# Modulation vector inside the scan, with a reordered VectorE step

## The edit

`ada_phase` and its barrier are dropped. The weights are loaded in 8 pieces, during the scan, into the buffer of the transposed x, which by then has been written out and turned into the drive. In steps 16 to 39 TensorE makes one 128x128 float32 product behind the last product of each stage; these steps are written out, and the loop over the steps is split in two around them. ScalarE adds the bias, one block in each of the steps 40 to 63. VectorE's order in the step is changed: in stage 0 `mix` comes from one instruction out of `net` and `slope`, with the factor of the slope moved into the cube; `known` of stage 0 moves to stage 1, that of stage 2 to the start of that stage; in stage 3 one instruction goes and the clip of `p` stands ahead of the two scan instructions; the wait for `mix` stands behind that for the products.

```diff
+ADA_AT, ADA_PER, ADA_SLOTS = 16, 3, 4
...
+        ada_bank = ps("ada_bank")
+        ada = sb("ada", [P, ADA, B], F32)
+        ada_bias = sb("ada_bias", [P, ADA], F32)
+        ada_w = [xT[:, i, 0:ADA_PER, :].rearrange("p b t -> p (b t)").rearrange("p (k n) -> p k n", k=C) for i in range(ADA_SLOTS)]
...
-            sp.dma_start(x_dram, xT[:, :, :, :]).then_inc(s_out, 16)
-            sp.wait_ge(s_w, 3)
-            sp.dma_start(cond_dram, condT[:, :, :]).then_inc(s_out, 16)
+            sp.dma_start(x_dram, xT[:, :, :, :]).then_inc(s_x_out, 16)
+            with nc.allow_non_contiguous_dma(reason="3072 bias values, once"):
+                sp.dma_start(ada_bias[:, :], io["L0_cond2_ada_b"].rearrange("(m p) -> p m", p=P)).then_inc(s_ada_bias, 16)
+
+            ada_w_view = io["L0_cond2_ada_w"].rearrange("(c p) n -> p c n", p=P)
+            sp.wait_ge(s_x_out, 16)
+            sp.wait_ge(s_drive, 2 * PAIRS)
+            for e in range(ADA // ADA_PER):
+                if e >= ADA_SLOTS:
+                    sp.wait_ge(s_ada, (e - ADA_SLOTS + 1) * ADA_PER)
+                sp.dma_start(ada_w[e % ADA_SLOTS], ada_w_view[:, :, e * ADA_PER * P:(e + 1) * ADA_PER * P]).then_inc(s_ada_w[e % ADA_SLOTS], 16)
+            sp.wait_ge(s_ada_done, ADA)
+            sp.dma_start(ada_dram, ada[:, :, :]).then_inc(s_out, 16)
...
+            def ada_block(m):
+                act.activation(ada[:, m, :], ada_bank[:, m * B:(m + 1) * B], ACT.Identity, bias=ada_bias[:, m:m + 1]).then_inc(s_ada_done, 1)
+
             for t in range(T):
                 one_step(t)
+                if ADA_AT + ADA <= t < ADA_AT + 2 * ADA:
+                    if t == ADA_AT + ADA:
+                        act.wait_ge(s_ada_bias, 16)
+                        act.wait_ge(s_ada, ADA)
+                    ada_block(t - ADA_AT - ADA)
...
+            def ada_part(m, k):
+
+                e = m // ADA_PER
+                if m % ADA_PER == 0 and k == 0:
+                    pe.wait_ge(s_ada_w[e % ADA_SLOTS], 16 * (e // ADA_SLOTS + 1))
+                at = m % ADA_PER * P
+                return pe.matmul(ada_bank[:, m * B:(m + 1) * B], ada_w[e % ADA_SLOTS][:, k, at:at + P], condT[:, k, :],
+                                 start=(m == 0 and k == 0), stop=(m == ADA - 1 and k == C - 1), skip_group_check=True)
...
+                    if ada_m is not None:
+                        part = ada_part(ada_m, s)
+                        if s == STAGES - 1:
+                            part.then_inc(s_ada, 1)
+
+            with pe.Fori(0, ADA_AT // PE_UNROLL) as steps:
                 for i in range(PE_UNROLL):
                     one_step(steps * PE_UNROLL + i)
+            for m in range(ADA):
+                one_step(ADA_AT + m, m)
+            with pe.Fori(0, (T - ADA_AT - ADA) // PE_UNROLL) as steps:
+                for i in range(PE_UNROLL):
+                    one_step(steps * PE_UNROLL + (i + ADA_AT + ADA))
...
                     v.wait_ge(s_mm, t * 2 * STAGES + (2 * s + half + 1))
+                    if half == 0 and s != 2:
+                        after("base")
                     v.tensor_tensor_scan(ys[:, to, at].rearrange("p c b n -> p (c b n)"), mix[:, at].rearrange("p c b n -> p (c b n)"),
                                          banks[2 * u + half][:, 0:C // 2 * B * 3], 0.0, ALU.mult, ALU.add).then_inc(s_q, 1)
                     if half == 0 and between is not None:
                         between()
-            def cubed(y):
-                own("cub", stt(cub[:, :, :], y, -1.0 / (3.0 * SCALE * SCALE), y, ALU.mult, ALU.mult))
-
-            def sloped(y):
+            def cubed(y, gain=1.0):
+                own("cub", stt(cub[:, :, :], y, -gain / (3.0 * SCALE * SCALE), y, ALU.mult, ALU.mult))
+
+            def sloped(y, first=1.0):
                 after("cub")
-                own("slope", stt(slope[:, :, :], cub[:, :, :], 1.0, y, ALU.add, ALU.mult))
+                own("slope", stt(slope[:, :, :], cub[:, :, :], first, y, ALU.add, ALU.mult))
             def based(s, of):
                 own("base", stt(mix[:, :, :, 1], slope[:, :, :], GAIN[s], of))
             y1, y2, y3 = [ys[:, s, :, :, 2] for s in (1, 2, 3)]
+
             def stage_0(t):
                 v.wait_ge(s_q, t * 2 * STAGES + 2)
                 v.tensor_scalar(q[:, :, :], ys[:, 0, :, :, 2], -CLAMP * SCALE, CLAMP * SCALE, ALU.max, ALU.min).then_inc(s_clip, 1)
                 low_part(t, 0, 0)
                 v.wait_ge(s_clip, t + 1)
-                cubed(q[:, :, :])
+                cubed(q[:, :, :], GAIN[0])
                 low_part(t, 0, 1)
+                sloped(q[:, :, :], 1.0 + GAIN[0])
                 v.wait_ge(s_net, t + 1)
-                own("known", stt(known[:, 0], net[:, :, :], H, q[:, :, :]))
-                sloped(q[:, :, :])
-                v.wait_ge(s_p, t + 1)
                 stt(rate[:, 0], p[:, :, :], -BETA, q[:, :, :]).then_inc(s_rate, 1)
                 after("slope")
-                based(0, known[:, 0])
-                after("base")
+                own("base", stt(mix[:, :, :, 1], net[:, :, :], H, slope[:, :, :]))
                 def between():
                     v.wait_ge(s_rate, t * 3 + 1)
@@ -334,37 +381,35 @@
                 result(t, 0, between)
             def stage_1(t):
-                own("known", stt(known[:, 1], rate[:, 0], -EPSILON * H * H, known[:, 0]))
+                own("known_0", stt(known[:, 0], net[:, :, :], H, q[:, :, :]))
                 v.wait_ge(s_q, t * 2 * STAGES + 4)
                 cubed(y1)
-                after("p_1")
-                stt(rate[:, 1], ps_[:, 1], -BETA, y1).then_inc(s_rate, 1)
+                after("known_0")
+                own("known", stt(known[:, 1], rate[:, 0], -EPSILON * H * H, known[:, 0]))
                 low_part(t, 1, 0)
                 sloped(y1)
                 low_part(t, 1, 1)
                 after("slope")
                 based(1, known[:, 1])
+                stt(rate[:, 1], ps_[:, 1], -BETA, y1).then_inc(s_rate, 1)
+                v.wait_ge(s_third, t + 1)
+                own("third_1", stt(thirds[:, 1], y1, THIRD, thirds[:, 0]))
                 v.wait_ge(s_rate, t * 3 + 2)
                 own("p_2", stt(ps_[:, 2], rate[:, 1], EPSILON * H, p[:, :, :]))
-                v.wait_ge(s_third, t + 1)
-                own("third_1", stt(thirds[:, 1], y1, THIRD, thirds[:, 0]))
-                after("base")
-                own("twice", stt(twice[:, :, :], net[:, :, :], 2 * H, q[:, :, :]))
                 def between():
-                    after("twice")
-                    own("known", stt(known[:, 2], rate[:, 1], -2 * EPSILON * H * H, twice[:, :, :]))
+                    own("twice", stt(twice[:, :, :], net[:, :, :], 2 * H, q[:, :, :]))
                 result(t, 1, between)
             def stage_2(t):
+                after("twice")
+                own("known", stt(known[:, 2], rate[:, 1], -2 * EPSILON * H * H, twice[:, :, :]))
                 v.wait_ge(s_q, t * 2 * STAGES + 6)
                 cubed(y2)
-                after("p_2")
                 stt(rate[:, 2], ps_[:, 2], -BETA, y2).then_inc(s_rate, 1)
                 low_part(t, 2, 0)
                 sloped(y2)
                 low_part(t, 2, 1)
-                after("third_1")
                 own("third_2", stt(thirds[:, 2], y2, 2 * THIRD, thirds[:, 1]))
                 after("slope")
                 based(2, known[:, 2])
@@ -376,24 +421,19 @@
             def stage_3(t):
                 v.wait_ge(s_q, t * 2 * STAGES + 8)
-                cubed(y3)
                 own("rate_3", stt(rate[:, 3], ps_[:, 3], -BETA, y3))
+                cubed(y3, GAIN[3])
                 low_part(t, 3, 0)
-                sloped(y3)
+                sloped(y3, THIRD + GAIN[3])
                 low_part(t, 3, 1)
-                after("late")
-                own("known", stt(thirds[:, 3], y3, THIRD, known[:, 3]))
                 v.wait_ge(s_psum, t + 1)
-                after("rate_3")
                 own("moved", stt(p_new[:, :, :], rate[:, 3], EPSILON * H / 3, p_sum[:, :, :]))
-                after("known")
-                based(3, thirds[:, 3])
-                after("base")
-
-                def between():
-                    v.tensor_scalar(p[:, :, :], p_new[:, :, :], (-CLAMP - SHIFT_P) * SCALE, (CLAMP - SHIFT_P) * SCALE,
-                                    ALU.max, ALU.min).then_inc(s_p, 1)
-                result(t, 3, between)
+                after("slope")
+                own("base", v.tensor_tensor(mix[:, :, :, 1], slope[:, :, :], known[:, 3], ALU.add))
+                after("moved")
+                v.tensor_scalar(p[:, :, :], p_new[:, :, :], (-CLAMP - SHIFT_P) * SCALE, (CLAMP - SHIFT_P) * SCALE,
+                                ALU.max, ALU.min).then_inc(s_p, 1)
+                result(t, 3)
...
-def ada_phase(nc, io, cond_dram, ada_dram):
...
-    scan_phase(nc, io, x_dram, trace_dram, cond_dram)
+    scan_phase(nc, io, x_dram, trace_dram, ada_dram)
```

(28 more changed lines are left out.)

## What the kernel has to compute

```
x = x + attn(scan(q0=cond, p0=cond, drive=x, coupling, bias))   # causal attention over the scan's trace
x = x + ffn(block(x, timestep_embed=cond, ada_w, ada_b, ...))

# scan: B=4 sequences, T=512 steps, N=512 values; one RK4 step
def derivative(q, p, drive):
    dq = q - q ** 3 / 3 - p + drive + tanh(q) @ coupling.T + bias
    dp = EPSILON * (q + ALPHA - BETA * p)
# four derivatives per step, then q and p are advanced and clipped to [-CLAMP, CLAMP]

# block: the modulation vector, for each of the 4 sequences
ada = cond @ ada_w + ada_b             # (4,512) @ (512,3072)
shift1, scale1, gate1, shift2, scale2, gate2 = split(ada, 6)
```

## Baseline

| what | value |
| --- | --- |
| time, median of 3 runs | 5511.95 us (5510.99 to 5513.26) |
| profiled execution, own time | 5501.18 us |
| its span in the profile | 5499.4 us |
| stretch 60 to 2908 us (the 512 steps): length | 2848.00 us |
| of it busy: TensorE, VectorE, ScalarE, GpSimd | 2100.05, 2670.60, 1066.02, 1200.19 us |
| granted TensorE clock there | 0.50 |
| stretch 3447 to 3508.8 us (`ada_phase`): length | 61.80 us |
| of it busy: TensorE, VectorE | 41.12, 0.47 us |
| granted TensorE clock there | 0.50 |

### Its profile

How to read it: one execution, slowest core, us unless ns; L and a number is a source line. 1 busy time by engine, 2 the same in 40 slices (tenths; PEclk the granted TensorE clock), 3 DMA queues, 4 the chain that set the end, 5 groups by cost and what they waited for, 6 DMA issues and landing times. The chain is left out here.

```text
span 5499.4 us, 212720 instructions
## 1 busy us (share of the span) xinstructions
PE 4413.1 (80%) x78665; PEld 3812.1 (69%) x78665; DVE 4183.3 (76%) x25970; ACT 2305.9 (42%) x10514; POOL 1722.9 (31%) x5965
## 2 busy tenths in 40 slices
PE   6777777777777777777776787699999999969999
PEld 5666666666666666666665566578777787758777
DVE  7999999999999999999995667377777777631123
ACT  3333333333333333333333566255555555432243
POOL 2444444444444444444443221123333323100000
PEclk5555555555555555555557999699999999989999
DMA  2000000000000000000002000322222222131121
GB/s 70 1 1 1 1 1 1 1 1 1 1 1 1 1 1 1 1 1 1 1 1 78 32 21 17 117 73 73 81 76 85 81 74 65 46 137 47 39 100 39
DMA packets 145838, 187.93 MB, mean 34 GB/s; under 512 B 9372, under 2 KB 75492, under 8 KB 145288
## 3 DMA queue, kind: packets, MB, share of 16 engines
q1 hardware_dynamic: 140800, 182.67, 10.0%
q0 software_dynamic: 624, 0.75, 0.1%
q10 hardware_dynamic: 3992, 0.17, 0.0%
HBM read 143.67 MB, written 39.90 MB: 33 GB/s over the span
## 5 line engine op out<-in xcount | busy, mean ns | idle before, releaser
L211 PE MATMUL bank<-tanh_parts,w_lo 128*128 128x4 f16 x32768 | 1208.3, 169 | 756.6 <-ACT tanh_parts L168 755.4
L211 PEld LDWEIGHTS bank<-tanh_parts,w_lo 128*128 128x128 f16 x32768 | 1033.6, 105 | 941.5 <-ACT tanh_parts L168 940.5
L168 ACT ACTIVATE tanh_parts<-ys 128x8 f16<-128x8 f32 x4096 | 857.5, 209 | 1801.2 <-DVE ys L298 1800.2
L219 PE MATMUL bank<-tanh_parts,w_hi 128*128 128x8 f16 x32768 | 1200.7, 173 | 2.9 <-issue 2.9
L219 PEld LDWEIGHTS bank<-tanh_parts,w_hi 128*128 128x128 f16 x32768 | 1059.5, 104 | 3.0 <-issue 3.0
L298 DVE TENSOR_TENSOR_SCAN ys<-mix,bank 128x24 f32<-128x24 f32 x4096 | 805.4, 202 | 125.3 <-PE bank L219 25.3
L169 ACT ACTIVATE tanh_full<-ys 128x8 f32<-128x8 f32 x4096 | 804.0, 196 | 0.0
L290 DVE TENSOR_TENSOR tanh_parts<-tanh_full,tanh_parts 128x8 f16<-128x8 f32 x4096 | 704.0, 172 | 1.3 <-ACT tanh_full L169 0.7
L1256 POOL TENSOR_TENSOR t_w_qk<-t_raw_qk,t_w_qk 128x512 fp32r<-128x512 f32 x128 | 168.1, 1335 | 765.0 <-ACT t_w_qk L1420 765.0
L475 PE MATMUL t_bank<-t_x,t_w_qk 128*128 128x512 f32 x1536 | 361.5, 391 | 12.8 <-DVE t_x L1676 12.8
L475 PEld LDWEIGHTS t_bank<-t_x,t_w_qk 128*128 128x128 f32 x1536 | 290.1, 189 | 73.9 <-DVE t_x L1676 13.5
(11 more groups left out here) (232 smaller groups left out, 9103.6 us busy)
## 6 DMA issues: line engine op xcount, KB each, us to landing
t_raw_qk<-L_cond_qkv_w_dram SPq DMA_DIRECT2D x128, 256.0 KB, 3.3
t_raw_vo<-L_cond_qkv_w_dram SPq DMA_DIRECT2D x16, 1024.0 KB, 5.1
t_raw_vo<-L_cond_out_w_dram SPq DMA_DIRECT2D x16, 1024.0 KB, 5.3
n<-t_parts SPq DMA_DIRECT2D x14, 1024.0 KB, 6.6
g_raw<-L_cond_ffn_w_dram SPq DMA_DIRECT2D x8, 1024.0 KB, 9.9
g_x<-n SPq DMA_DIRECT2D x8, 1024.0 KB, 8.7
ada_w<-L_cond_ada_w_dram SPq DMA_DIRECT2D x4, 1536.0 KB, 10.7
t_x<-n SPq DMA_DIRECT2D x6, 1024.0 KB, 6.9
```

What stands on the lines that cost most here:

```text
L168: act.activation(tanh_parts[:, u, at, :, 0], ys[:, s, at, :, 2], ACT.Tanh, scale=1.0 / SCALE).then_inc(s_th, 1)
L211: pe.matmul(sums[:, :, 2], w_lo[:, w_of, k, m * P:(m + 1) * P], tanh_parts[:, u, k, :, 0], start=(m % 2 == 0 and k == 0), stop=False, skip ...
L219: last = pe.matmul(sums[:, :, 1:3], w_hi[:, w_of, k, m * P:(m + 1) * P], tanh_parts[:, u, k], start=False, stop=(m % 2 == 1 and k == C - 1 ...
```

## Expected

The prediction took the serial modulation phase and the scan's ring (scan instruction, tanh, low products, high products) as setting the time: 5512 - 61 (phase) - 50 (order) + 10 (products) = 5411 us, range 5370 to 5462 us.

## Timing with the edit

The kernel now needs 1.8% less time.

The changed kernel took 5410.06 us (median of 4 runs, 5406.78 to 5415.6) against 5511.47 us of the kernel before in the same session; the ratio is 0.9817, 95% interval 0.98 to 0.9834. The profiled executions took 5413.09 and 5501.18 us, their spans are 5411.5 and 5499.4 us, 87.9 us apart.

What follows compares the result with a forecast made beforehand.

Steps and rivals of the forecast that it cites:

- The phase is serial, and all of its 61 us go: Modulation phase: nothing else runs in its 61.3 us and attention needs only its result, so all of it goes.
- The products cost 0.1 us each, 10 us in all: Scan: each of 96 products takes 0.43 us in a TensorE gap of 0.33 us, delaying about 0.1 us.
- The new order saves up to 72 us, I count 50: Scan, VectorE: stages 0 and 3 fall to 0.33 us gaps, 0.14 us a step, 72 us; 50 counted for other waits.
- TensorE's idle time of 0.40 us ahead of stages 0 and 1: Scan: 0.33 us of the gap is the ring's own latency, the extra 0.07 us VectorE being late with `mix`.
- 0.33 us as was forecast: Scan: TensorE's idle time between stages once the new order stops `mix` being late; taken as the ring's own latency.
- The sum came out: Whole kernel: 5512 - 61 - 50 + 10 = 5411 us; faster by over 0.2% given 0.93.

## Afterwards

### Why the prediction was right

The main cause of the result is the dropped phase: 61.3 us from its first transfer to the next phase's, and with it alone (the vector made within the scan, the old order of VectorE) the kernel took 5444.0 us, ratio 0.9892 (50 to 68 us less). VectorE's new order gave the rest: alone it took the kernel to 5463.4 us, ratio 0.9924 (32 to 51 us less), and the scan's own stretch from 2876.5 to 2843.9 us.

- *The phase is serial, and all of its 61 us go.* Right. Nothing else ran in the phase, and now attention's first transfer stands 524.2 us behind the last scan instruction, where the dropped phase's first transfer stood 522.2 us behind it.
- *The products cost 0.1 us each, 10 us in all.* Wrong; they cost nothing. Steps 16 to 39 took 5.550 us each, steps 40 to 63 5.551 us. The step that failed set the product's 0.43 us against TensorE's idle time of 0.33 us. That idle time begins where the record of the last product ends, 0.17 us behind its start, and products overlap; the engine takes the next one earlier (0.03 us behind the last one's start in the changed kernel). The room is from start to start: from the last product of a stage to the first of the next it is 0.50 us at least, and two records of 0.21 us fit.
- *The new order saves up to 72 us, I count 50.* The sign was right; the size was not, 33.6 us in the scan. Two steps of it failed. First, TensorE's idle time of 0.40 us ahead of stages 0 and 1 was read as VectorE being late with `mix`, and no more. In stage 3, ahead of stage 0, `mix` was done 0.14 us before the scan instruction started. In the kernel before, the scan instruction of stages 0 and 3 waits for `mix` and for the products, and the one for the products is an instruction of its own, with the scan instruction 0.064 us behind it. Changing only the order of the two waits in stage 3 of the kernel before took 0.043 us from that stage, and the kernel to a ratio of 0.9971; for stage 0, where `mix` is done 1.376 us into the stage and the products' wait is met at 1.356 us, no run parts the two. Second, TensorE's idle time between stages did not show all that holds a stage. In stage 3 of the changed kernel that time is 0.33 us as was forecast, yet the stage lasts 1.431 us and not 1.353: TensorE stalls among the high products, for the tanh's remainder of the second half, which stands behind `slope` on VectorE, and in three steps of four behind a `cub` of 0.23 instead of 0.17 us, with GpSimd's copy of the drive beside it. With the remainder ahead of `slope` the changed kernel fell to 5381.3 us, a step by 0.055 us. Stage 0 hardly gained (1.426 to 1.412 us): `mix` starts 0.10 us earlier there, but takes 0.22 instead of 0.18 us, and the wait for it is now the one that comes last and stands by itself. With one more instruction made to wait for `mix` in that place the stage took 1.438 us.
- *What the prediction did not name* is the largest gain of the order: stage 1, from 1.382 to 1.354 us, 14 us of the 33.6. There the tanh's remainder took 0.219 us while GpSimd worked on the new rate, and 0.171 us once the rate is made later. That move alone, in the kernel before, freed TensorE (the last product that the scan instruction needs started 0.026 us earlier) but did not change the time (ratio 1.0008, 0.9999 to 1.0018), for the scan instruction then stood behind `twice`; the change moves that as well. And 6.3 us of the 33.6 (1.7 of them in stage 1) are 24 stages of the kernel before that lasted 0.18 to 0.37 us longer than usual, with VectorE standing still; the changed kernel has none, and their cause is open.
- *The sum came out* because the two errors point against each other: 50 - 10 = 40 us were forecast for the scan, 33.6 were measured. With the phase that makes 101 us forecast, against 101.4 us between the medians but 87.9 us between the two profiled executions. Executions of one kernel differ by several microseconds, and attention alone, whose code is the same in all kernels, takes 1334 to 1343 us, on the whole the longer the more of it TensorE spends at its lower clock. The agreement to a microsecond is chance.

The Trainium skill, page "Perfetto Trace Analysis", section "Identifying Dependency Chains", says that an instruction with waits on several engines may have EventSemaphore instructions put ahead of it. The trace agrees: the kernel before has 1024 of them at the line of the products' wait, two for each of the 512 steps; here the scan instruction follows such an instruction by 0.064 us.

### What to carry to other kernels

A small piece of work could be put behind the last product of each round of a chain at no cost here, and whether it fits is read from start to start of the products around it, not from the idle time between their records. Where an instruction waits for two things, write first the wait that is met last (in these kernels it stayed on the instruction), and the other behind it. When a gap ahead of a run of products closes and the stage does not get shorter, look for a stall within the run: its row gets longer. Look too at what another engine starts at the same moment, and compare steps in which it starts later.

### What was not expected of the hardware

The wait that stands by itself costs 0.064 us from its own record to the instruction behind it, though its record is 0.021 us long. An instruction of VectorE on 128x8 elements took 0.219 us when one of GpSimd started 0.02 us ahead of it; with GpSimd's moved away it took 0.171 us. Another, on 128x16 elements, took 0.23 us beside GpSimd's copy and 0.17 us in the steps where the copy came later. Not every neighbour costs: the same remainder in stage 2 starts 0.01 us behind one of GpSimd and takes 0.16 us. The Trainium skill, page "SBUF — State Buffer", section "SBUF: two separate sides", says that VectorE and GpSimd share a pair of ports, which one instruction holds to its end while the other waits; the 0.05 and 0.06 us here agree in kind, but GpSimd's instructions last about 0.22 us and a wait to their end is not what the rows show, and no run tells the port from another cause. And 24 steps of TensorE's program written out, some 130 us of it, ran no slower than the loop: 5.550 us a step against 5.551.
